# Weighing the values of 16 heads of 32 columns: float32 products in four row groups, or float32r products of high and low parts in one

### What is the reference?

```python
HEADS, HEAD_DIM = 16, 32
a = _layer_norm(audio_kv, ln_gamma, ln_beta)                      # 8 x 375 x 512
Q = (hidden_states @ Wq.T).reshape(B, Tt, HEADS, HEAD_DIM).transpose(0, 2, 1, 3)
K = (a @ Wk.T).reshape(B, Ta, HEADS, HEAD_DIM).transpose(0, 2, 1, 3)
V = (a @ Wv.T).reshape(B, Ta, HEADS, HEAD_DIM).transpose(0, 2, 1, 3)
scores = jnp.einsum('bhtd,bhsd->bhts', Q, K) * scale
scores = jnp.where(mask, scores, jnp.float32(-jnp.inf))
attn = jax.nn.softmax(scores, axis=-1)
out = jnp.einsum('bhts,bhsd->bhtd', attn, V)
out = out.transpose(0, 2, 1, 3).reshape(B, Tt, D) @ Wo.T
return hidden_states + jnp.tanh(gate) * out
```

### Which lines change?

The values and the turned probabilities are kept as high and low float32r parts: ScalarE makes every head's high part, VectorE the low part. The weighing becomes nine float32r products per head instead of three float32 ones. They all write rows 0 to 31 of a bank, four heads side by side in columns, and VectorE copies each bank to its 32 rows of `o`. The stacks of q and k have two buffers instead of four and are loaded in other places of the queue, the fourth weight in pieces of 32 rows. GpSimd makes the context's parts one batch earlier, keys start on half of them, and the filling pieces stand in other slots (keys in 2 to 7, values in 8 to 13, output in 14 and 15).

```diff
-        q_s = sb("q_s", [96, 4, 4, L], F32R)
-        k_s = sb("k_s", [96, 4, 4, KEYS], F32R)
-        v_s = sb("v_s", [KT, 2, 3, D])
+        q_s = sb("q_s", [96, 2, 4, L], F32R)
+        k_s = sb("k_s", [96, 2, 4, KEYS], F32R)
+        v_h, v_l = (sb(n, [KT, 2, 3, D], F32R) for n in ("v_h", "v_l"))
...
-        pt = sb("pt", [KT, 4, 3, L])
+        pt_h, pt_l = (sb(n, [KT, PTS, 3, L], F32R) for n in ("pt_h", "pt_l"))
...
-        spread = sb("spread", [P, 512])
-        inv_sum, o = spread[0:L].rearrange("l (h r) -> l h r", r=32), spread[:, 0:4 * L]
+        spread = sb("spread", [L, 512])
+        o = sb("o", [P, 4 * L])
...
-            if n in (1, 2):
-                of.append(("query", 2 * n + 2, [0] * 6))
             if n >= 1:
                 of.append(("inverse", n - 1, [1]))
             if n in (1, 2):
-                of.append(("query", 2 * n + 3, [1] * 6))
+                of.append(("query", 2 * n + 2, [1] * 6))
             if n + 1 < B:
-                of += [("key", 4 * n + 4, [2, 2, 2, 2, 3, 3]), ("key", 4 * n + 5, [3, 3, 4, 4, 4, 4])]
+                for t in range(4):
+                    of.append(("key", 4 * n + 4 + t, [2 + (6 * t + part) // 4 for part in range(6)]))
+                for t in range(3):
+                    of.append(("value", 3 * n + 3 + t, [8 + (6 * t + part) // 3 for part in range(6)]))
             if n >= 1:
-                of.append(("output", n - 1, [5, 5, 5, 6, 6, 6]))
-            if n + 1 < B:
-                of += [("value", 3 * n + 3 + t, [7 + 2 * t] * 3 + [8 + 2 * t] * 3) for t in range(3)]
-                of += [("key", 4 * n + 6, [13, 13, 13, 13, 14, 14]), ("key", 4 * n + 7, [14, 14, 15, 15, 15, 15])]
+                of.append(("output", n - 1, OUTPUT_SLOTS if n + 1 < B else [8, 8, 9, 9, 10, 10]))
+            if n in (1, 2):
+                of.append(("query", 2 * n + 3, [15] * 6))
             return of
...
-                    sp.dma_start(stage[:, k % 2, c], scratch_w[k, c * P:(c + 1) * P, :]).then_inc(w_landed[k % 2][c], 16)
+                    if k == 3:
+                        for q in range(4):
+                            r = (4 * q + c) * 32
+                            sp.dma_start(stage[32 * q:32 * q + 32, 1, c], scratch_w[k, r:r + 32, :]).then_inc(w_landed[1][c], 16)
+                    else:
+                        sp.dma_start(stage[:, k % 2, c], scratch_w[k, c * P:(c + 1) * P, :]).then_inc(w_landed[k % 2][c], 16)
...
                     sp.wait_ge(q_stored[u], 96 * (n // 4 + 1))
-                if n >= 1:
-                    sp.wait_ge(s_ready, HEADS2 * (n - 1) + 4 * t + 4)
+                if k >= 2:
+                    sp.wait_ge(s_ready, 4 * k - 4)
                 for x in range(3):
                     rows = slice(32 * x, 32 * x + 32)
-                    sp.dma_start(q_s[rows, t].bitcast(F32), q_dram[n, x, t].rearrange("(j d) l -> d j l", j=4))\
+                    sp.dma_start(q_s[rows, t % 2].bitcast(F32), q_dram[n, x, t].rearrange("(j d) l -> d j l", j=4))\
                       .then_inc(qk_landed[t], 16)
-                    sp.dma_start(k_s[rows, t].bitcast(F32), k_dram[n, x, t].rearrange("(j d) k -> d j k", j=4))\
+                    sp.dma_start(k_s[rows, t % 2].bitcast(F32), k_dram[n, x, t].rearrange("(j d) k -> d j k", j=4))\
                       .then_inc(qk_landed[t], 16)
...
                 store_keys(k)
-                load_stacks(k)
+                if k < 2:
+                    load_stacks(k)
...
             for n in range(B):
+                if n in (2, 3):
+                    store_queries(2 * n + 1)
                 if n in (1, 2):
                     store_queries(2 * n + 2)
-                    store_queries(2 * n + 3)
+                load_stacks(4 * n + 2)
                 if n + 1 < B:
                     load_mask(n + 1)
                     store_keys(4 * n + 4)
-                    load_stacks(4 * n + 4)
-                    store_keys(4 * n + 5)
-                    load_stacks(4 * n + 5)
+                load_stacks(4 * n + 3)
+                if n + 1 < B:
                     if n + 2 < B:
                         load_context(n + 2)
-                    store_keys(4 * n + 6)
-                    load_stacks(4 * n + 6)
-                    store_keys(4 * n + 7)
-                    load_stacks(4 * n + 7)
+                    for t in range(1, 4):
+                        store_keys(4 * n + 4 + t)
+                    load_stacks(4 * n + 4)
+                    load_stacks(4 * n + 5)
...
-            split_context(0)
+            for c in range(DC):
+                split_context(0, c)
+            for c in range(DC):
+                split_context(1, c)
             for n in range(B):
-                if n >= 1:
-                    repeat(n - 1)
-                if n + 1 < B:
-                    split_context(n + 1)
-            repeat(B - 1)
+                for c in range(3):
+                    if n + 2 < B:
+                        split_context(n + 2, c)
+                repeat(n)
+                if n + 2 < B:
+                    split_context(n + 2, 3)
...
             def turned(H):
-
                 act.wait_ge(pt_ready, H + 1)
-                if H >= 4:
-                    act.wait_ge(o_ready, H - 3)
-                act.activation(pt[:, H % 4], T[0][0:KT, 0:3 * L].rearrange("k (c l) -> k c l", c=3), ACT.Copy)\
-                   .then_inc(pt_even, 1)
-
-            def spread_out(n):
-                act.wait_ge(turned_inv, n + 1)
-                act.activation(o, bank("inverse", n)[:, 0:4 * L], ACT.Copy).then_inc(spread_made, 1)
+                if H >= PTS:
+                    act.wait_ge(o_ready, H - PTS + 1)
+                act.activation(pt_h[:, H % PTS], T[H % 2][0:KT, 0:3 * L].rearrange("k (c l) -> k c l", c=3), ACT.Copy)\
+                   .then_inc(pt_hi, 1)
...
             for n in range(B):
                 for s in range(HEADS2):
                     H = HEADS2 * n + s
+                    exp(H + 1)
+                    turned(H)
                     fill(n, s)
-                    exp(H + 1)
-                    if H % 2 == 0:
-                        turned(H)
-            spread_out(B - 1)
...
             def weigh(H):
-                n, h = H // HEADS2, H % HEADS2
-                g, p = h // 4, h % 4
-                pe.wait_ge((pt_even, pt_odd)[H % 2], H // 2 + 1)
+                n, h, j = H // HEADS2, H % HEADS2, H % 4
+                pe.wait_ge(pt_lo, H + 1)
                 if h == 0:
-                    pe.wait_ge(v_even, 2 * n + 2)
-                    pe.wait_ge(v_odd, n + 1)
-                    if n >= 2:
-                        pe.wait_ge(scaled, n - 1)
-                for c in range(3):
-                    last = pe.matmul(O[n % 2][32 * p:32 * p + 32, g * L:(g + 1) * L], v_s[:, n % 2, c, 32 * h:32 * h + 32],
-                                     pt[:, H % 4, c, :], start=c == 0, stop=c == 2)
+                    pe.wait_ge(v_lo, 3 * n + 3)
+                if j == 0 and H >= 8:
+                    pe.wait_ge(o_copied, H // 4 - 1)
+                terms = [(v, p, c) for v, p in ((v_l, pt_h), (v_h, pt_l), (v_h, pt_h)) for c in range(3)]
+                for k, (v, p, c) in enumerate(terms):
+                    last = pe.matmul(O[H // 4 % 2][0:32, j * L:(j + 1) * L], v[:, n % 2, c, 32 * h:32 * h + 32], p[:, H % PTS, c, :],
+                                     start=k == 0, stop=k == 8)
                 last.then_inc(o_ready, 1)
...
                     pe.wait_ge(w_lo, 8)
-                    pe.wait_ge(ctx_lo, 4 * n + 4)
+                if part < 2:
+                    pe.wait_ge(ctx_lo, 4 * n + 2 * part + 2)
...
                 n, t = k // 3, k % 3
-                vec.wait_ge(v_ready, k + 1)
-                if n >= 2:
-                    vec.wait_ge(o_ready, HEADS2 * (n - 1))
-                vec.tensor_copy(v_s[:, n % 2, t, :], bank("value", k)[0:KT, :]).then_inc(v_odd, 1)
+                vec.wait_ge(v_hi, k + 1)
+                vec.tensor_tensor(v_l[:, n % 2, t, :], bank("value", k)[0:KT, :], v_h[:, n % 2, t, :], ALU.subtract)\
+                   .then_inc(v_lo, 1)
...
             def turned(H):
-
-                vec.wait_ge(pt_ready, H + 1)
-                if H >= 4:
-                    vec.wait_ge(o_ready, H - 3)
-                vec.tensor_copy(pt[:, H % 4], T[1][0:KT, 0:3 * L].rearrange("k (c l) -> k c l", c=3)).then_inc(pt_odd, 1)
+                vec.wait_ge(pt_hi, H + 1)
+                vec.tensor_tensor(pt_l[:, H % PTS], T[H % 2][0:KT, 0:3 * L].rearrange("k (c l) -> k c l", c=3), pt_h[:, H % PTS],
+                                  ALU.subtract).then_inc(pt_lo, 1)
+
+            def copy_out(k):
+
+                n, q = k // 4, k % 4
+                vec.wait_ge(o_ready, 4 * k + 4)
+                if q == 0 and n >= 1:
+                    vec.wait_ge(o_lo, n)
+                vec.tensor_copy(o[32 * q:32 * q + 32, :], O[k % 2][0:32, 0:4 * L]).then_inc(o_copied, 1)
...
             def scale(n):
```

(136 more changed lines are left out.)

### Where does the old version spend its time?

How to read it: one execution, slowest core, us unless ns; L and a number is a source line. 1 busy time by engine, 2 the same in 40 slices (tenths; PEclk the granted TensorE clock), 3 DMA queues, 4 the chain that set the end, 5 groups by cost and what they waited for, 6 DMA issues and landing times. The chain is left out here.

```text
span 3418.8 us, 50296 instructions
## 1 busy us (share of the span) xinstructions
PE 3076.0 (90%) x17668; PEld 2775.2 (81%) x17668; DVE 1805.2 (53%) x4321; ACT 1644.9 (48%) x4079; POOL 980.1 (29%) x791
## 2 busy tenths in 40 slices
PE   4579898898779998989999999988999999999699
PEld 4478787887668776879998998988898999999597
DVE  5368888778734335444554545464545444454531
ACT  2367777777633333344444444433444444444250
POOL 0123332233111111224344344331343344344200
PEclk7789999999989998999999999999999999999799
DMA  7632222221155443753444434437434344333111
GB/s 274 173 91 90 78 84 80 79 79 52 66 159 163 142 141 107 205 140 96 92 120 100 105 104 104 106 88 199 115 96 113 95 105 113 90 101 77 40 47 56
DMA packets 328579, 372.84 MB, mean 109 GB/s; under 512 B 197340, under 2 KB 248712, under 8 KB 328336
## 3 DMA queue, kind: packets, MB, share of 16 engines
q1 hardware_dynamic: 328336, 369.67, 40.0%
HBM read 277.54 MB, written 92.06 MB: 108 GB/s over the span
## 5 line engine op out<-in xcount | busy, mean ns | idle before, releaser
L861 DVE CUSTOM_DVE_ANT_0 gqa_probs<-gqa_S,gqa_mask 112x375 f32<-112x375 f32 x512 | 276.8, 541 | 145.0 <-PE gqa_S L702 141.3
L2332 DVE TENSOR_TENSOR wide_pc_l<-wide_C,wide_pc_h 128x448 fp32r<-128x448 f32 x256 | 159.7, 624 | 366.6 <-ACT wide_pc_h L1978 366.6
L2118 PE MATMUL wide_A<-wide_ctx_h,wide_wk_l 128*128 128x376 f32 x1024 | 348.8, 341 | 4.6 <-DVE wide_wk_l L2293 4.6
L2118 PE MATMUL wide_A<-wide_ctx_l,wide_wk_h 128*128 128x376 f32 x1024 | 345.3, 337 | 0.0
L2118 PE MATMUL wide_A<-wide_ctx_h,wide_wk_h 128*128 128x376 f32 x1024 | 344.6, 337 | 0.0
L2306 DVE SCALAR_TENSOR_TENSOR wide_k_l<-wide_A,wide_vecs,wide_k_h 128x375 fp32r<-128x375 f32 x256 | 155.4, 607 | 334.9 <-ACT wide_k_h L1947 334.8
L710 PEld LDWEIGHTS gqa_T<-ident,gqa_probs 112*125 112x125 f32 x1536 | 235.6, 195 | 103.2 <-ACT gqa_probs L579 66.7
L579 ACT ACTIVATE gqa_probs<-gqa_probs,gqa_neg_max 112x375 f32<-112x375 f32 x512 | 309.7, 605 | 18.1 <-DVE gqa_neg_max L861 18.1
L710 PE MATMUL gqa_T<-ident,gqa_probs 112*125 112x112 f32 x1536 | 268.4, 285 | 55.4 <-ACT gqa_probs L579 37.2
L2104 PE MATMUL wide_C<-wide_pt_h,wide_nat_l 125*128 125x448 f32 x768 | 286.6, 373 | 29.6 <-DVE wide_pc_l L2332 27.0
L568 ACT ACTIVATE gqa_pt_h<-gqa_T 125x336 fp32r<-125x336 f32 x512 | 230.7, 451 | 156.1 <-PE gqa_T L710 154.3
(11 more groups left out here) (382 smaller groups left out, 8137.3 us busy)
## 6 DMA issues: line engine op xcount, KB each, us to landing
wide_ctx_raw<-ctx_transposed SPq DMA_DIRECT2D x64, 752.0 KB, 5.2
wide_nat_raw<-in_ctx SPq DMA_DIRECT2D x64, 750.0 KB
wide_q<-wide_queries SPq DMA_DIRECT2D x64, 448.0 KB, 13.4
mha_k_s<-mha_keys SPq DMA_DIRECT2D x96, 188.0 KB, 3.1
wide_queries<-wide_pt_h SPq DMA_DIRECT2D x64, 224.0 KB, 2.9
wide_queries<-wide_pt_l SPq DMA_DIRECT2D x64, 224.0 KB, 3.5
wide_o<-wide_appended SPq DMA_DIRECT2D x64, 224.0 KB, 6.7
gqa_ctx_raw<-ctx_transposed SPq DMA_DIRECT2D x16, 752.0 KB, 4.5
```

Source lines behind the costliest of these rows:

```text
L861: vec.tensor_tensor_reduce(probs[:, H % PROBS, :], Sb[H % 2][0:L, 0:S], mask[:, n % 2, :], -1.0, FLT_MAX, ALU.add, ALU.min, neg_max[:, h:h ...
L2118: last = pe.matmul(A[t % 2][:, 0:KEYS], l[:, c, cols], r[:, c, :], start=c == 0 and k == 0, stop=c == DC - 1 and k == 2)
L2332: vec.tensor_tensor(w_pc_l[:, c, :, cols], C[c % 2][:, 0:4 * L].rearrange("p (j l) -> p j l", j=4), w_pc_h[:, c, :, cols], ALU.subtract).t ...
```

### What were the times without the change?

| what | us |
| --- | --- |
| time, median of three runs | 3416.46 (3412.55 to 3420.34) |
| profiled execution, its time | 3420.83 |
| profiled execution, its span | 3418.8 |
| TensorE busy, whole span | 3076.0 (90%) |
| from 1000 to 1305 us, inside the gated layer (305 us): TensorE busy | 295.34 |
| same stretch: VectorE / ScalarE / GpSimd busy | 120.76 / 117.71 / 40.51 |
| ScalarE, one exponential / its accumulator read / one copy of turned probabilities | 0.599 / 0.191 / 0.449 |

### What happened to the run time?

The edit hardly moved the run time (-0.48%).

The changed kernel takes 3403.44 us, median of five runs (3396.06 to 3404.45), against 3416.46 us for the kernel before, also five runs by then. The ratio is 0.9952 with a 95% interval of 0.9931 to 0.9972, so between 10 and 24 us are gained; the medians differ by 13 us. The profiled execution took 3396.06 us, with a span of 3394.3 us, and is the fastest of the five, so its own distance to the profile before is larger than that of the medians. Half of that distance lies in the gated layer: from its first score to its last product it took 352.4 us in this profile and 364.8 us before.

A forecast was written before the change was run, and what follows sets the result against it. TensorE was taken to set the gated layer's pace. Savings of about 20 us (weighing) and 12 us (context parts), against losses of about 3 (ScalarE), 1 (extra splitting) and 3 us (operand waits), gave -25 us: 3391 us, range 3368 to 3422.

The forecast's parts named there:

- a cheaper weighing on an engine that is hardly idle: Gated layer, TensorE setting the pace: score and weighing take 0.87 us instead of 1.03, about 20 us over 128 heads.
- A float32r record costs 65 to 75 ns, so a head saves 0.16 us: Gated layer's weighing: nine float32r records per head take about 0.63 us, with no cost of entering; about 20 us saved.
- The float32 weighing pays about 0.1 us when it is entered and something when it is left: Gated layer: full-float weighing with 32-row outputs seems to cost about 0.1 us on entering, something similar on leaving.
- 12 us from context parts made earlier: TensorE's waits for the context's parts, 19.7 us on one bank: 12 us counted as saved, the first load still late.
- ScalarE takes over the pace of the last batch, 3 us lost: Last batch's 16 heads: ScalarE does 0.60 + 0.19 + 0.45 us per head and sets the pace, about 3 us lost.
- Scores wait for their operands, which have two buffers instead of four, 3 us: Scores may wait for their operands, which have two buffers instead of four; about 3 us lost.
- The other side: 98 ns a record would make the kernel slower: Gated layer: nine records cost 0.88 us, heads lose 12 us; with operand-buffer waits every batch 3430 us; chance of slower 0.16.

### Why the prediction held, and where its sum was off

The main cause of the gain is the cheaper weighing, and most of it was paid back by a wait that the change made itself: in six of the eight batches TensorE stood about 4 us, because stores of keys queued behind a load of 752 KB for a later batch. Three float32 products of 32 columns became nine float32r products, and a score with its weighing fell from 1.03 to 0.72 us, for 128 heads 40 us by the trace. With the context load out of the way of the key stores, putting the float32 products back costs 35.8 us (3365.2 to 3401.0). In the kernel as changed it costs only 23.3 us (3403.5 to 3426.8), since there part of what the faster heads save is spent idle: TensorE's six waits came to 24.4 us with the float32r products and 13.2 us with the float32 ones. The wait is worth 38.2 us: moving one load behind the key stores in the queue brought the changed kernel from 3403.5 to 3365.2 us. What remains of the change, with float32 products and without the wait, is 20.8 us faster than the kernel before (3421.8 to 3401.0). These three steps lead from one kernel to the other, so 20.8 + 35.8 - 38.2 adds up to the 18.4 us measured on that chip by construction; the first comparison gave 13 us.

The traces tell how much of this lies in the gated layer. From its first score to its last product it took 364.8 us before, 352.4 and 354.3 us as changed, 314.9 us with the load moved, 369.2 us with the float32 products put back, and 351.5 us with both. So there the weighing is worth 36.6 us, the wait 37.5 to 39.4 us, and what remains 13.3 us; the change as a whole gained 10.5 to 12.4 us. Up to 8 us of the differences of the medians are not found there, and the other layers are not touched by the change. The longest of them took from 1858 to 1869 us in the six profiles, with the same code, so a few us of each figure above are scatter.

The forecast was 3391 us, 25 us faster, in a range of 3368 to 3422 us; measured were 3403. The side and the range are right, and the step that carried the forecast, a cheaper weighing on an engine that is hardly idle, is what the runs show. But two terms were wrong, one by 16 to 20 us too little gain and the other by some 35 us too little loss. That they partly made up for each other, so that the time came within 12 us, is luck.

- *A float32r record costs 65 to 75 ns, so a head saves 0.16 us.* Direction right, size too small by half: the nine records come 53 ns apart and a head saves 0.31 us. The price was set, without a working, below a row of four float32r products of 128 columns, 98 ns each, with 125 columns of weights. The new products have 112 moving columns in place of 128, an eighth less, which by itself would leave 86 ns as an estimate; the other difference is the weights, of which 32 columns are loaded instead of 125. So the weights are the likely reason, but no run changed them alone. The Trainium skill, "TensorE: Matmul & The Clock Gate", section "LDWEIGHTS (loading the stationary operand)", puts the time of a weight load in proportion to its columns. The trace agrees in direction: the records of weight loads last 110 ns with 32 columns and 188 ns with 125, which is less than in proportion.
- *The float32 weighing pays about 0.1 us when it is entered and something when it is left.* Right as to entering; leaving was not tested by itself. With float32 products put back, now all into rows 0 to 31, a score is again followed after 0.34 us and not 0.24, so the other row groups are not what costs. The Trainium skill, "TensorEngine Tiling (Array Packing)", section "Key Properties", says that a change of the tiling mode drains TensorE; that fits the rows, but no run here shows which mode either product runs in.
- *12 us from context parts made earlier.* TensorE's waits for them, 14.92 us once and 2.4 us four times, are gone from the trace. The first two rows below are the gated layer of the kernel before and of the one with float32 products and the load moved: TensorE is busy for 336 us in both, and idle for 15.3 us in place of 28.5. So the 13 us that remain there are idle time, 24.5 us of waits for context parts less some 11 us of new ones. That fits the 12 us, but no run took this part alone.
- *ScalarE takes over the pace of the last batch, 3 us lost.* Right in kind, smaller in size. From 1296.50 to 1303.84 us six slots of the last batch take 1.22 us each, about ScalarE's 1.24 us a head, where such a slot takes TensorE 1.03 us when it doesn't wait (1310.69 to 1311.72 us). That is some 1 us in these six. Against the kernel before nothing is lost there: slots without filling took 1.38 us.
- *Scores wait for their operands, which have two buffers instead of four, 3 us.* The wrong wait: no score waited for a load of the stacks. A buffer did run short, but that of the keys, whose number the change left alone: by giving all four keys of a batch the slots 2 to 7, in place of two pairs far apart, the change cut the time until a buffer is filled again from five slots or more to three. Then a 752 KB load, issued directly ahead of a key's stores, held those back until ScalarE stood 5 to 6 us at the next copy but one, and with it everything behind it in its order. This was the term of 38 us that the sum lacked. The clue was in the diff, in the new slots beside an old order of the queue.
- *The other side: 98 ns a record would make the kernel slower.* It did not come, by the 53 ns above.

```profile
973.10:1337.90 364.80, 336.27 (x2061) 270.50 (x2059) 141.78 (x412) 139.04 (x392) 46.85 (x64) 0.96 0.47 135
973.50:1325.00 351.50, 336.18 (x2061) 270.05 (x2059) 191.87 (x523) 168.28 (x455) 45.56 (x64) 0.98 0.50 138
975.00:1310.00 335.00, 297.53 (x2336) 262.52 (x2335) 181.59 (x499) 160.58 (x434) 42.58 (x60) 0.93 0.50 140
975.00:1275.00 300.00, 285.14 (x2350) 252.79 (x2349) 183.01 (x502) 161.76 (x438) 45.10 (x63) 0.98 0.57 158
```

The last two of these rows (stretch and length, then TensorE's busy time first and its granted clock third from the end) are the heads of the changed kernel and of the one with the load moved, and they account for the 38 us. TensorE is idle for 37.5 us in the one and 14.9 us in the other, 22.6 us less. And the granted clock is 0.93 in the one and 0.98 in the other: 7% of 335 us less 2% of 300 us is 17 us at full speed, an estimate, and a little of it falls into the idle time. Behind each of the six waits the granted clock was 0.50 for 3 us or more, and behind the one shown above three transposes took 0.94 us in place of 0.48. With the load moved it stayed at 1.00 there.

### What carries over to other kernels?

When work is pulled into fewer slots, check each buffer that it fills against the time that its emptying takes, and look at what stands ahead of that emptying in the same queue: a load that nobody needs soon can cost more there than the change gains. Price a product by a row with the same weight columns as well as the same moving columns. An engine that works in order turns a late buffer into a wait of all that stands behind it, so the late transfer may be three steps away from the engine that is seen idle.

### What did the runs show of the hardware?

- Nine float32r products of 32 weight columns and 112 moving ones took 0.48 us. Three float32 products of the same shape, six records, took 0.69 us, plus 0.1 us more from the score to the first of them. Three times the products were cheaper than one set.
- Records of weight loads lasted 110 ns with 32 columns and 188 ns with 125.
- The cost around the float32 products was the same in rows 0 to 31 alone as when the heads went through four row groups: 0.34 us and 0.69 us both times.
- A 752 KB load ahead of stores of 188 KB on one queue held ScalarE, which needed their buffer, for 5.4 to 6.1 us in each of six batches. With the load behind the stores one wait of 2.6 us was left.
- Behind each of six idle times of 3.5 to 4.2 us TensorE's granted clock was 0.50 (1.2 GHz) for 3 us or more, and then 1.00 again. Behind two of the four waits of 2.4 us in the kernel before the next transposes kept their 0.48 us, behind the other two they took 0.81 us.
